# One register decision for eight block loads, a reordered drain, and four banks for turned rows in an attention and mixture-of-experts kernel

### What does this kernel compute?

```python
x = hidden_states
x = layernorm(x + attention(x, c_attn_w, c_attn_b, c_proj_w, c_proj_b, cam_gate, cam_w0, cam_w1))

logits  = einsum('ed,btd->bte', gate_w, x)
weights, indices = top_k(sigmoid(logits) + gate_b, 4)
weights = weights / weights.sum(-1, keepdims=True)
shared  = (silu(x @ w1_shared) * (x @ w3_shared)) @ w2_shared
h       = silu((x @ w1_routed[e]) * (x @ w3_routed[e]))        # for each expert e
routed  = sum over the chosen e of weight[e] * (h @ w2_routed[e])
out = layernorm(shared + routed)
```

### What does the change do?

It touches four places. (1) The first eight block loads take three register values, loaded once after the load of block 0; block 1 waits for all of pass 1, block 2 for what the expert of block 7 asks for, and blocks 3 to 7 for no pass. (2) In iteration 0 the load of block 2 comes after the copy of block 1's rows and the activation of block 0, no longer before them. (3) The store of the last block but one moves behind the last high copy; the Sqrt table load moves ahead of the last store; TensorE makes ten idle transposes ahead of the last `block_down`. (4) The output norms have three groups in place of five, in a new order, and the last three tiles are scaled by VectorE. Beside these, the turned rows of the second batch use four PSUM banks in place of three.

```diff
-    TAB_N = SC_AT + EARLY * (TOPK - 1)
+    TAB_N = SC_AT + TOPK - 1
...
         def xt_bank(n):
...
-            return 4 + n % 3
+            return 3 + n % 4
         def xt_free(n):
...
-            return n - 2
+            return n - 3
...
-        NORM_GROUPS = [(0, 2), (2, 6), (6, 10), (10, 14), (14, 16)]
+        NORM_GROUPS = [(0, 6), (6, 11), (11, 16)]
+        BY_DVE = [13, 14, 15]
...
-            for t in range(TILES):
-                sp.wait_ge(out_ok, t + 1)
+            for t in (0, 1, 2, 3, 4, 5, 6, 7, 8, 9, 10, 13, 11, 14, 12, 15):
+                sp.wait_ge(*((out_dv, t - 12) if t in BY_DVE else (out_ok, t + 1)))
                 sp.dma_start(out_tiles[t], acc[:, t, :]).then_inc(out_st, 16)
...
             def load_block(b):
...
-                if 0 < b < EARLY:
-
-                    landed = [act.value_load(tab[0:1, SC_AT + EARLY * k + b:SC_AT + EARLY * k + b + 1], min_val=16,
-                                             max_val=16 * TILES + 16) for k in range(min(b, TOPK - 1))]
-                    for k, r in enumerate(landed):
-                        act.wait_ge(sc_st[k + 1], r)
-                        nc.scalar.activation(gate[:, TOPK * b + k:TOPK * b + k + 1], ones[:, :], ACT.Copy).then_inc(warm_ok, 1)
+                if b == 1:
+                    act.wait_ge(sc_st[1], 16 * TILES + 16)
+                elif b == 2:
+
+                    for k, needed in enumerate(landed):
+                        act.wait_ge(sc_st[k + 1], needed)
+                        nc.scalar.activation(gate[:, k:k + 1], ones[:, :], ACT.Copy).then_inc(warm_ok, 1)
...
             load_block(0)
+            landed = [act.value_load(tab[0:1, SC_AT + k:SC_AT + k + 1], min_val=16, max_val=16 * TILES + 16)
+                      for k in range(TOPK - 1)]
...
                 if b == 0:
                     shared_store(NBLK - 1)
-                    load_block(2)
                 if b:
                     block_h_hi(b - 1)
                 if b + 1 < MAXB:
                     block_x_hi(b + 1)
                 if b < MAXB:
                     block_silu(b)
-                if b == 1:
+                if b == 0:
+                    load_block(2)
+                elif b == 1:
                     for n in range(3, 7):
                         load_block(n)
-                elif 1 < b < MAXB - 5:
+                elif b < MAXB - 5:
                     load_block(b + 5)
-                if b:
+                if b and b != MAXB - 1:
+                    if b == MAXB:
+                        block_store(b - 2)
+                        nc.scalar.activation(warm[:, :], ones[:, :], ACT.Sqrt).then_inc(warm_ok, 1)
                     block_store(b - 1)
-            nc.scalar.activation(warm[:, :], ones[:, :], ACT.Sqrt).then_inc(warm_ok, 1)
...
+            out_root(0)
+            out_norms(0, range(0, 5))
+            out_root(1)
+            out_norms(0, range(5, 6))
+            out_norms(1, range(6, 10))
+            out_root(2)
+            out_norms(1, range(10, 11))
+            out_norms(2, range(11, 13))
...
+            out_stats(0, 6)
+            norm_variance(slice(0, 6), TILES + 6)
+            out_stats(6, 7)
+            out_factors(0)
+            out_stats(7, 11)
+            norm_variance(slice(6, 11), TILES + 11)
+            out_stats(11, 13)
+            out_factors(1)
+            out_stats(13, 16)
+            norm_variance(slice(11, 16), TILES + 16)
+            out_factors(2)
+            for t in BY_DVE:
+                norm_tile(t, out_dv)
...
-            pe.wait_ge(xt_lo, TB * (BATCH + 1) + TPB)
+            pe.wait_ge(xt_lo, TB * (BATCH + 1) + TPB + 1)
             first(2)
...
                 if b:
                     block_h(b - 1)
+                if b == MAXB:
+                    idle_turns(10)
```

More of the change, by code:

```diff
@@ L107, in post_ln_attention_moe_kernel @@
         warm = sb("warm", [P, 1])
-        gate = sb("gate", [P, EARLY * TOPK])
+        gate = sb("gate", [P, TOPK])
         stat = sb("stat", [P, 8, TILES])
@@ L221, in post_ln_attention_moe_kernel @@
         cnt, nblk, cum_ex, cum_in = (bstf[:, NE * i:NE * (i + 1)] for i in range(4))
-        sc_need = crow[:, 0:EARLY * (TOPK - 1)].rearrange("p (k b) -> p k b", b=EARLY)
+        sc_need = crow[0:1, 0:TOPK - 1]
         y_cnt = crow[0:1, 32:32 + 2 * TOPK].rearrange("p (s k) -> p s k", s=2)
@@ L236, in post_ln_attention_moe_kernel @@
         raw_ld = [sem(f"raw_ld{s}") for s in range(3)]
-        id_step, turn_ok = sem("id_step"), sem("turn_ok")
+        id_step = sem("id_step")
         wp_hi, wp_lo = sem("wp_hi"), sem("wp_lo")
@@ L277, in post_ln_attention_moe_kernel @@
         g_ld = [sem(f"g_ld{t}") for t in range(TILES)]
-        out_ok, out_st = sem("out_ok"), sem("out_st")
+        out_ok, out_dv, out_st = sem("out_ok"), sem("out_dv"), sem("out_st")
         HEAD = [("K", 0, 0), ("Q", 0, 0), ("K", 0, 1), ("Q", 0, 1), ("C", 0, 0), ("C", 0, 1)]
@@ L832, in load_block @@
                     act.wait_ge(sc_st[0], 16 * TILES + 16)
-                if 0 < b < EARLY:
-                    landed = [act.value_load(tab[0:1, SC_AT + EARLY * k + b:SC_AT + EARLY * k + b + 1], min_val=16,
-                                             max_val=16 * TILES + 16) for k in range(min(b, TOPK - 1))]
-                    for k, r in enumerate(landed):
-                        act.wait_ge(sc_st[k + 1], r)
-                        nc.scalar.activation(gate[:, TOPK * b + k:TOPK * b + k + 1], ones[:, :], ACT.Copy).then_inc(warm_ok, 1)
+                if b == 1:
[4 more added lines that the diff above has]
+                        nc.scalar.activation(gate[:, k:k + 1], ones[:, :], ACT.Copy).then_inc(warm_ok, 1)
                 elif b == EARLY:
-                    for k in range(1, TOPK):
+                    for k in range(2, TOPK):
                         act.wait_ge(sc_st[k], 16 * TILES + 16)
@@ L906, in _, with out_root, out_norms @@
                     block_silu(b)
-                if b == 1:
+                if b == 0:
+                    load_block(2)
+                elif b == 1:
                     for n in range(3, 7):
                         load_block(n)
-                elif 1 < b < MAXB - 5:
+                elif b < MAXB - 5:
                     load_block(b + 5)
-                if b:
+                if b and b != MAXB - 1:
+                    if b == MAXB:
+                        block_store(b - 2)
+                        nc.scalar.activation(warm[:, :], ones[:, :], ACT.Sqrt).then_inc(warm_ok, 1)
                     block_store(b - 1)
-            nc.scalar.activation(warm[:, :], ones[:, :], ACT.Sqrt).then_inc(warm_ok, 1)
-            for n, (t0, t1) in enumerate(NORM_GROUPS):
+            def out_root(n):
+                t0, t1 = NORM_GROUPS[n]
                 act.wait_ge(ve_ok, BATCH + n + 1)
                 nc.scalar.activation(rstd[:, 1, t0:t1], rstd[:, 0, t0:t1], ACT.Sqrt).then_inc(sq_ok, 1)
+            def out_norms(n, tiles):
                 act.wait_ge(nm_ok, BATCH + n + 1)
-                for t in range(t0, t1):
+                for t in tiles:
                     nc.scalar.activation(acc[:, t, :], acc[:, t, :], ACT.Identity, bias=rstd[:, 0, t:t + 1],
                                          scale=rstd[:, 2, t:t + 1]).then_inc(out_ok, 1)
+            out_root(0)
[6 more added lines that the diff above has]
+            out_norms(2, range(11, 13))
             for s in range(2):
@@ L1203, in dispatch @@
                 nc.vector.tensor_copy(tab[0:1, 0:MAXB + 1], block_e[0:1, :])
-                late = sc_need[0:1, :, :]
                 for k in range(1, TOPK):
-                    last = nc.vector.tensor_scalar(late[:, k - 1, :], block_e[0:1, 0:EARLY], float(k), 16.0 * TILES,
+                    last = nc.vector.tensor_scalar(sc_need[:, k - 1:k], block_e[0:1, EARLY - 1:EARLY], float(k), 16.0 * TILES,
                                                    ALU.is_ge, ALU.mult)
                 link(last)
-                nc.vector.tensor_scalar(tab[0:1, SC_AT:TAB_N].rearrange("p (k b) -> p k b", k=TOPK - 1), late, 16.0, None, ALU.add)
+                nc.vector.tensor_scalar(tab[0:1, SC_AT:TAB_N], sc_need, 16.0, None, ALU.add)
                 upto = [1, TOPK, MAXB + 1]
@@ L1299, in out_stats, with out_factors @@
                     nc.vector.bn_aggr(bag[:, t, :], bst[:, t, :]).then_inc(bag_ok, 1)
[L1302 to L1310, removed]
+            def out_factors(n):
+                norm_factors(BATCH + n + 1, slice(*NORM_GROUPS[n]))
+            out_stats(0, 6)
[11 more added lines that the diff above has]
+                norm_tile(t, out_dv)
         @block.tensor
@@ L1371, in idle_turns @@
                     ins = nc.tensor.transpose(bank(2)[:, 0:P], ident[:, :], ident[:, :])
-                ins.then_inc(turn_ok, 1)
+                ins.then_inc(id_step, 1)
             pe.wait_ge(id_step, 2)
@@ L1380, in _ @@
                     x_transposed(range(TPB))
-                    pe.wait_ge(turn_ok, 1)
```

(3 more changed lines are left out.)

### What did one profiled run look like?

How to read it: one execution, slowest core, us unless ns; L and a number is a source line. 1 busy time by engine, 2 the same in 40 slices (tenths; PEclk the granted TensorE clock), 3 DMA queues, 4 the chain that set the end, 5 groups by cost and what they waited for, 6 DMA issues and landing times.

```text
span 1102.4 us, 17633 instructions
## 1 busy us (share of the span) xinstructions
PE 1065.2 (97%) x5709; PEld 934.1 (85%) x5709; DVE 448.0 (41%) x986; ACT 385.1 (35%) x728; POOL 577.1 (52%) x571
## 2 busy tenths in 40 slices
PE   9999999999999999999879999999999999999991
PEld 7888888888888887888779999999999999999991
DVE  5356334336643436864323323323333332322225
ACT  4234322224432225222233333333333333333335
POOL 4120500022022026177799967987387994888680
PEclk9999999999999999999889999999999999999995
DMA  6300365620025995078866696665455664699996
GB/s 212 105 11 1 105 229 191 225 91 11 0 63 191 308 338 178 17 254 299 317 186 180 179 216 189 180 174 160 126 163 163 186 174 127 160 224 220 213 163 199
DMA packets 90721, 185.41 MB, mean 168 GB/s; under 512 B 12560, under 2 KB 40976, under 8 KB 89488
## 3 DMA queue, kind: packets, MB, share of 16 engines
q10 hardware_dynamic: 26944, 88.22, 23.7%
q1 hardware_dynamic: 46928, 58.06, 18.1%
q0 software_dynamic: 16768, 38.02, 15.4%
HBM read 136.03 MB, written 89.98 MB: 205 GB/s over the span
## 4 chain that ended last, share of the span: by engine, by line
PE 95%; DVE 2%; ACT 1%; ACTq 1%; issue 0%; DMA 0%
PE ps L1318 85%; PE ps L1669 3%; PE ps L1684 2%; PE ps L1494 1%; PE ps L1460 1%; PE ps L1324 1%; DVE bst L1296 1%; ACTq L835 1%; DVE R L932 0%; DMA acc<-_attn_hidden_states_dram 0%; ACT acc L921 0%; DVE scratch L1228 0%; ACT scratch L880 0%; ACT R L603 0%; ACTq L774 0%
## 5 line engine op out<-in xcount | busy, mean ns | idle before, releaser
L1318 PE MATMUL ps<-R 128*128 (+2 forms) x4683 | 1005.9, 369 | 12.7 <-DVE R L932 12.7
L1318 PEld LDWEIGHTS ps<-R 128*128 128x128 f32 (+1 forms) x4683 | 819.4, 189 | 127.5 <-issue 17.2
L932 DVE TENSOR_TENSOR R<-ps,R 128x512 fp32r<-128x512 f32 (+1 forms) x282 | 182.0, 651 | 437.6 <-ACT R L870 270.2
L515 POOL TENSOR_TENSOR R<-raw,R 128x352 fp32r<-128x352 f32 (+2 forms) x165 | 171.1, 1037 | 12.9
L513 POOL TENSOR_TENSOR R<-raw,ones 128x352 fp32r<-128x352 f32 (+2 forms) x165 | 139.5, 846 | 67.8 <-PE ps L1318 56.1
L476 POOL TENSOR_TENSOR R<-raw,ones 128x512 fp32r<-128x512 f32 x27 | 29.2, 1081 | 263.0 <-PE ps L1318 214.5
L594 POOL DMA_INDIRECT acc<-expert_rows_dram,pos x64 | 99.5, 1555 | 19.9 <-issue 18.3
L603 ACT ACTIVATE R<-ps 128x512 fp32r<-128x512 f32 x124 | 70.4, 596 | 93.2 <-PE ps L1494 46.2
L851 ACT ACTIVATE R<-ps 128x512 fp32r<-128x512 f32 x79 | 47.3, 598 | 140.8 <-PE ps L1669 140.6
L880 ACT ACTIVATE scratch<-ps,small 128x512 f32<-128x512 f32 x79 | 54.4, 688 | 100.2 <-PE ps L1318 85.3
L560 POOL DMA_INDIRECT sorted_tokens_dram<-acc,pos x64 | 65.0, 1016 | 41.2 <-DVE pos L1187 22.0
(11 more groups left out here) (149 smaller groups left out, 496.6 us busy)
## 6 DMA issues: line engine op xcount, KB each, us to landing
raw<-in_L_ffn_w_routed_dram SPq DMA_DIRECT2D x128, 176.0 KB, 2.6
R<-sorted_tokens_dram ACTq DMA_DIRECT2D x79, 260.0 KB, 3.1
sorted_tokens_dram<-_attn_hidden_states_dram ACTq DMA_DIRECT2D x5, 4095.0 KB, 14.6
expert_rows_dram<-scratch ACTq DMA_DIRECT2D x79, 256.0 KB, 3.6
raw<-in_L_ffn_w_routed_dram SPq DMA_DIRECT2D x32, 256.0 KB, 2.7
acc<-_attn_hidden_states_dram SPq DMA_DIRECT2D x23, 256.0 KB, 4.3
raw<-in_L_attn_c_attn_w_dram SPq DMA_DIRECT2D x17, 256.0 KB, 6.1
acc<-shared_rows_dram POOLq DMA_DIRECT2D x16, 256.0 KB, 14.5
```

The lines of the kernel that those rows point to most:

```text
L515: nc.gpsimd.tensor_tensor(lo, src, hi.bitcast(f32), ALU.subtract).then_inc(fw_lo, 1)
L932: nc.vector.tensor_tensor(dst, src, hi.bitcast(f32), ALU.subtract).then_inc(done, 1)
L1318: ins = nc.tensor.matmul(dst, lhs(a), rhs(b_), start=first and i == 0, stop=last and i == 2)
```

### How fast was the old version?

| | before |
|---|---|
| median of 3 runs | 1105.76 us (1104.54 to 1107.41) |
| the profiled execution: its own time | 1104.29 us |
| the profiled execution: its span | 1102.4 us |
| mean granted TensorE clock | 0.983 of full speed |
| TensorE (PE) busy | 1065.2 us, 97% |
| GpSimd (POOL) busy | 577.1 us, 52% |
| VectorE (DVE) busy | 448.0 us, 41% |
| ScalarE (ACT) busy | 385.1 us, 35% |
| chain that ended last | PE 95%, DVE 2%, ACT 1%, ScalarE's queue 1% |

### Did it help?

Run time went down by 1.6%.

| | before | after |
|---|---|---|
| median | 1105.15 us (1103.80 to 1107.41, 4 runs) | 1087.67 us (1086.25 to 1089.64, 4 runs) |
| ratio | | 0.9841, 95% interval 0.9818 to 0.9865 |
| the profiled execution: its own time | 1104.29 us | 1088.11 us |
| the profiled execution: its span | 1102.4 us | 1086.3 us |
| TensorE busy, mean granted clock | 1065.2 us, 0.983 | 1063.3 us, 0.993 |

The kernel is 17.5 us faster (1105.15 - 1087.67), and the interval of the ratio is 1.35% to 1.82%. The two profiled executions differ by 16.1 us of span.

What follows compares the result with a forecast made beforehand. The prediction took TensorE to bound the kernel almost everywhere, with gains only in its idle gaps and the drain. It summed 10.9 + 1 + 6 = 17.9 us, forecasting 1088 us, range 1082 to 1095.

Steps and rivals of the forecast that it cites:

- TensorE is the bound and gains only in gaps: Whole kernel: TensorE bounds it almost everywhere, so gains come only where TensorE idles, and in the drain, where it is done.
- The start of the expert phase gives 10.9 us: Start of expert phase: first gap loses about 2.8 us, second all 5.6 us, and the slow stretch with it 2.5 us.
- Experts 0 to 2 fill more than eight blocks, so block 2 waits for no late pass: Early block loads: block 7 belongs to no later expert than 2; otherwise TensorE idles some 10 us more, 1109 us.
- The slow stretch after the first gap stays: Start of expert phase, matmuls behind the gap ahead of block 1: they probably stay slow, so no gain was counted.
- A fourth PSUM bank for the turned rows gives 1 us: Second batch's turned rows: 0.63 us of waiting goes, and some 0.4 us at the refill after it, 1 us together.
- The drain gives 6 us: End of kernel: last low copy 1 us earlier, last scaling 6.4 us earlier, stores near their own limit, so 6 us.
- The sum: Whole kernel: expert phase 10.9, turned rows 1 and drain 6 us make 17.9 us, so 1088 us.

Runs made afterwards that it cites:

- both parts of the early loads alone: Kernel of before with only three register values for the first eight block loads and block 2's load moved later: 1094.18 us, ratio 0.9902.
- the decision alone: Kernel of before with only three register values in place of eighteen register loads, block 2's load not moved: 1095.88 us, ratio 0.9915.

### Why was the prediction right, and where it was wrong?

The main cause of the 17.5 us is that ScalarE no longer reads a table entry into a register ahead of every early block load. Eighteen such loads (0.28 us in the median, 1.39 us at most) with their register operations and gates stood in its queue among the copies that TensorE waits for, twelve of them ahead of those behind the gap of 5.61 us. With three loads and three gates in their place, and the rest as before, the kernel took 1095.88 us against 1105.60 us, 9.7 us of the gain. The second cause is the drain: with its changes alone (later stores, an earlier Sqrt table load, ten idle transposes, larger norm groups, three tiles scaled by VectorE) the kernel took 1099.18 us against 1105.47, 6.3 us less.

**TensorE is the bound and gains only in gaps.** Right. Its busy time changed by only 1.9 us (1065.2 to 1063.3); of its two long gaps at the start of the expert phase, 4.68 and 5.61 us, 2.12 us is left.

**The start of the expert phase gives 10.9 us.** Right: with both parts of the early loads alone the kernel took 1094.18 us against 1105.47, 11.3 us less. The terms were 2.8 us from the first gap (the trace: 2.6), all 5.6 us of the second (absent in the trace), and the slow stretch behind it, 2.5 us (21 matmuls in 4.26 us in place of 6.81). The prediction put the second gap ahead of block 2's second half; the trace has it behind that half, ahead of the down product of block 1, which changes none of the terms. Block 2's load moved alone gives 2.1 us, the decision alone 9.7 us, and together 11.3 us, which within the noise of the runs is their sum.

**Experts 0 to 2 fill more than eight blocks, so block 2 waits for no late pass.** Right in what it was for. The three gates behind the register values ran without a wait at 539.50 us, while the last scatter pass was issued until 550.6 us; so the eighth block belongs to expert 0, 1 or 2. That they fill more than eight isn't shown.

**The slow stretch after the first gap stays.** Right for the changed kernel, whose 12 matmuls after it took 3.33 us (3.88 before), but by chance: with the early loads alone a gap of 2.0 us was followed by 12 matmuls in 2.17 us. From the start of these 12 to the next run of 21 it is 6.26 us in the changed kernel and 4.60 us there, so the slow stretch is worth some 1.7 us from one execution to another.

**A fourth PSUM bank for the turned rows gives 1 us.** This step failed. TensorE did win it, 1.3 us in all: it was 0.64 us behind at 407 us, where the two traces differ for no reason in the change (GpSimd's first memset, released by TensorE, is at 407.29 before and 407.93 after), and 0.63 us ahead at 446.8 us. But the ranks' matmuls, some 10 us later, need the router's work on VectorE, which in the six traces with three banks was ready between 1.1 us before TensorE and 0.3 us after it: TensorE waits 0.92 us there in the changed kernel, and not at all before. With the four banks alone the kernel took 1105.63 us against 1105.47, a ratio of 1.000 (0.999 to 1.001). So nothing of the 1 us is seen, though a part of it would hide in the noise. What was missing was to look for the next wait of TensorE for another engine behind the gap.

The chain that ended last in the changed kernel shows who is late there. It goes through VectorE's router lines and begins at GpSimd's last constant:

```profile
443.32 0.06 POOL GWT L546
...
443.48 0.24 DVE small L1151
...
457.55 0.34 DVE crow L1169
...
457.93 0.28 PE ps L1610
```

**The drain gives 6 us.** Right in its sum, with two terms that missed in opposite directions: with the drain alone the kernel took 1099.18 us against 1105.47, 6.3 us less; in the profiled pair, from the last run of 21 matmuls to the end, it was 31.0 us and is 25.3. VectorE's last low copy ends some 0.8 us sooner after that run, where 1 us was forecast, and from there to the end of the last scaling it is 15.1 us in place of 22.0. So the last scaling ends 7.7 us earlier, where 6.4 us were forecast. For the stores the prediction held back 0.4 us, but they took 2.0 us: from the last scaling to the end it is now 4.5 us and was 2.5. That the two misses nearly cancel is luck. The source view of the stores shows the last one issued at 1082.9 us, 1.1 us behind the last scaling, and a slowest landing of 3.0 us where it was 2.1:

```profile
L460 SPq DMA_DIRECT2D out_dram<-acc x16: 332/332/646, 1072.8 to 1082.9; - x16
...
DMA to landing us min/median/max: 2.0/2.1/3.0
```

Of the drain's gain, 3.4 us belong to the larger norm groups with three tiles on VectorE (1102.24 us against 1105.60), which fill VectorE's wait of 3.89 us for the first square root and take the one of 1.94 us for the last down to 0.76. The prediction named the load of the Sqrt table as one thing that leaves the path. It does: the chain that ended last had its 1.28 us before, and after goes from the last low copy straight to VectorE's statistics. The Trainium skill, "ScalarE: Activation LUTs", section "What ACT_TABLE_LOAD costs", puts a switch of set at about 2.66 us, 1.28 us of load and 1.38 us of drain. The trace agrees with the load, 1.28 us both before and after, but not with the drain: ScalarE is idle for only 0.39 us ahead of it, so here the switch takes 1.7 us at most.

**The sum.** 10.9 + 1 + 6 = 17.9 us was forecast and 17.5 us came. The parts alone add up to 11.3 + 6.3 - 0.2 = 17.4 us; early loads and drain were each a little larger than forecast and the turned rows' 1 us was missing, so that the sum came closer than its terms is luck.

### What carries over to other kernels?

Look at what an engine's own queue does between the copies that the bounding engine waits for: register loads and DMA issues aren't counted as busy time, yet twelve register loads, with the register operations, gates and issues that belong to them, held ScalarE for some 8.7 us (549.90 to 558.6) and cost 5.6 us of TensorE and a slow stretch behind it. A decision that is a little too strict, but is taken once at an idle moment, was better here than seven exact ones, since the passes that it waits for had landed. Before a closed gap is counted as a gain, find the next place where the bounding engine meets another one, and how much slack that one has: in the drain and in the expert phase there was enough, at the ranks there was between none and 1.1 us.

### What was unexpected of the hardware?

- The same short idle time didn't always cost the clock. Ahead of the last nine matmuls TensorE idled 2.17 us both before and with the norm groups alone; the nine took 3.34 us in the former and 2.34 us in the latter. Gaps of 2.0 to 2.1 us ahead of block 1 were followed by 12 matmuls in 2.17, 2.74 or 3.33 us. The windows view of before shows the slow nine (stretch, length, then TensorE's busy time; the granted clock is the third number from the end, 0.66):

```profile
1078.00:1081.60 3.60, 3.34 (x9) 2.19 (x9) 2.25 (x7) 0.09 (x1) 0.00 (x0) 0.66 0.69 153
```

- GpSimd's wait for the shared weights' DMA varied between 10.19 and 12.51 us over the eight traces, although no part of the change moves work ahead of that point; that is enough to move a wait of TensorE by more than the change to the turned rows is worth.
